# Attention over all 16 heads at once, a token tile in 24 chunks by ranges of queries and keys, 576 transposing sums for 640

## The chip, the cores and the metric

The kernel runs on one core of one Trainium2 chip. The metric is device microseconds (us) from the first to the last instruction of an execution; the runs are compared by their median. The engines are named as in the profile: PE multiplies matrices (PEld is its weight load), DVE is the vector engine, ACT the scalar engine with its function tables, POOL the general one (GpSimd), SP the queue that starts DMAs.

## The reference

Two layers over 4 x 1024 tokens of 256 channels, each an attention-like part plus a feed-forward part. Only the last layer's part is touched here. Its attention mixes, within one token and one head, the 64 channels with each other:

```python
Q = (x @ Wq + bq).reshape(b, s, H, C) * inv_sqrt_c      # H, C = 16, 64
K = (x @ Wk + bk).reshape(b, s, H, C)
V = (x @ Wv + bv).reshape(b, s, H, C)
scores = jnp.einsum('bshq,bshk->bshqk', Q, K)           # per token and head: 64 x 64
mask = jnp.triu(jnp.ones((C, C), dtype=bool), 1)        # query q sees keys k <= q
scores = jnp.where(mask, -inf, scores)
w = jax.nn.softmax(scores, axis=-1)
attn = jnp.einsum('bshqk,bshk->bshq', w, V).reshape(b, s, HID)
return attn @ Wo + bo
```

Its feed-forward part is down(silu(gate(x)) * up(x)) with 768 hidden channels.

## The kernel before

Routing, the recurrence with the shared experts, the routed experts and their combination take the first 1000 us. `attention_and_ffn` does the rest, 128 tokens (a tile, one token to a partition) at a time, 32 tiles. The first two tiles are written out, the others run in a hardware loop with two tiles to a pass (`unit_loop`). A tile is two units of 8 heads (`HU`), h = 0 and 1.

A unit computes for 8 heads all products q[i] k[j] with j <= i. Row x of its score tile holds the products whose query is x places behind the key: q[x + j] k[j] for all j. So one multiply of the query tile from x on with the whole key tile gives it. A row is stored in a frame of its own, with zeros in front, at its queries' places; hence the sum over all rows, query by query, is the sum over keys. `plan_chunks` cuts the 64 rows into 16 chunks of 4 rows: 2048 elements a partition in the first chunk down to 128 in the last, in the order blocks 0, 1, half of 3, 2, rest of 3 (a block is 16 queries). Each chunk goes through the engines like this:

- DVE, `products`: query times key (L1352). K lies in PSUM (`kp`). It waits until the chunk that held the same frames (`HELD_BY`, 4, 6 or 16 chunks back) has been summed.
- POOL: subtracts a bound of the query's maximum, m (L1244). m comes from running maxima and minima of K (two scans on DVE, L1368 and L1371) times the positive and the negative part of q (POOL, L1221, L1224, L1228).
- ACT: exp (L1315).
- DVE, `times_v`, three chunks later (`LAG`): times V, which lies in PSUM as `vp` (L1360).
- PE, `sum_den` and `sum_num`: every 128 columns (16 queries of 8 heads) of every row are transposed and added in PSUM (L1460), den from the exps and num from their products with V, one chunk later. These are the transposing sums: (16 + 12 + 8 + 4) x 4 = 160 of each in a unit, 640 in a tile.

Around them, tables of chunk numbers in each engine's program place the rest: the projections of K, Q and V for the next unit (PE, two matmuls by 512 columns low and high half and one for the bias, L1432, L1437, L1439, all into the one PSUM tile `work`), their copies out of `work` by ACT (`keep_k` L1261, `keep_q` L1267 to L1271, `keep_v` L1276) and into PSUM (`show_k` L1286, `show_v` L1291), the inverse of den (ACT, a logarithm and an exponential with a table load each, L1297 and L1299, then three steps on DVE, L1378, L1381, L1387), gate and up (PE L1448), silu (ACT L1304), their product (POOL L1233), the last products `down` (PE L1484, L1490) and the sum that makes the output row (DVE L1395).

Every engine works through its list in order; a waiting instruction holds up all behind it. A line of DVE's table reads:

```python
SCAN = ({4: 0, 5: 1}, {4: 0, 5: 1})
DIVIDE = ({10: 0, 12: 1, 13: 2}, {7: 0, 10: 1, 13: 2})
OUTPUT = (1, 6)
```

that is, in unit h after the multiplies of chunk c. PE's tables are `K_LOW` to `V_HIGH`, `UP` and `DOWN`; the last `down` stands at (1, 2).

Of the kernel before, what the change touches and what calls it, by code (L numbers as in the profile page):

```python
# [1057 lines left out]

def plan_chunks():

    out = []
    for a, rows, low, high in ((0, 4, 0, BLK), (1, 4, 0, BLK), (3, 4, 0, BLK // 2), (2, 4, 0, BLK), (3, 4, BLK // 2, BLK)):
        for r in range(low, high, rows):
            out.append((a, r, rows, C - a * BLK - r))
    return out


CHUNKS = plan_chunks()
NCH = len(CHUNKS)


def held_by(c):

# [14 lines left out]
def attention_and_ffn(nc, k, io, scratch):  # L1088
    with ExitStack() as ctx:
# [562 lines left out]
```

## Time and profile before

| | |
|---|---|
| median of 3 runs | 4177.27 us (4171.39 to 4180.08) |
| the profiled execution | 4178.75 us, its span 4177.0 us |
| mean granted PE clock | 0.955 (0.99 to 1.00 from 1100 us on) |
| busy, share of the span | PE 90%, PEld 79%, DVE 80%, ACT 48%, POOL 81% |
| first subtraction of the attention stage | 1027.72 us |

The profile's page names, for each group of instructions, the line, the engine, what it writes and reads, how often it came, its busy time and mean duration, and what ended the idle time before it. The trace answers closer questions: groups by shape in a stretch, who waited for whom, and the instructions in order of time. A duration in the trace overlaps a little with the next instruction of the same engine, so the step from start to start is what a row costs in a full queue.

### The profile page before, as it was taken

How to read it: one execution, taken by the hardware profiler on the slowest of the kernel's cores; microseconds unless marked ns; L12 is line 12 of the kernel's file. 1: busy time of each engine (PE TensorE's matmuls, PEld its weight loads, DVE VectorE, ACT ScalarE, POOL GpSimd, SP SyncE). 2: the span in 40 equal slices, each digit the busy share in tenths (PEclk: the TensorE clock that was granted, in tenths of full speed). 3: DMA queues.
4: the chain of work that ended last, by engine and by line, in shares of the span. 5: the costliest groups of instructions: out<-in, count | busy, mean ns of one | idle time of the engine just before them, and what ended most of it. 6: DMA issues, size and time to landing. Idle time of an engine off the chain costs nothing.

```text
span 4177.0 us, 79448 instructions
## 1 busy us (share of the span) xinstructions
PE 3751.8 (90%) x28097; PEld 3309.7 (79%) x28097; DVE 3323.2 (80%) x3965; ACT 2025.1 (48%) x2724; POOL 3375.8 (81%) x1756
## 2 busy tenths in 40 slices
PE   3592899966999999999999999999999999999999
PEld 2251788855888888888888888888888888888888
DVE  8537455547898898989888988889888989888887
ACT  1010333334555555555555555555555555555555
POOL 1677455523999899989898989989998999899987
PEclk7696999988999999999999999999999999999999
DMA  9221566675000000000000000000000000000000
GB/s 380 98 104 62 174 184 190 191 276 189 4 5 5 5 5 5 5 5 6 5 7 6 5 5 5 5 5 5 5 5 5 5 5 6 5 5 5 7 5 5
DMA packets 110649, 209.75 MB, mean 50 GB/s; under 512 B 16608, under 2 KB 77280, under 8 KB 110304
## 3 DMA queue, kind: packets, MB, share of 16 engines
q1 hardware_dynamic: 84192, 140.90, 10.4%
q0 software_dynamic: 21504, 59.93, 3.9%
q8 instruction: 231, 3.78, 0.4%
q10 hardware_dynamic: 4608, 4.20, 0.3%
q14 instruction: 114, 0.93, 0.1%
HBM read 183.34 MB, written 107.74 MB: 70 GB/s over the span
## 4 chain that ended last, share of the span: by engine, by line
POOL 40%; issue 30%; PE 4%; DVE 1%; ACT 0%; POOLq 0%; DMA 0%; ACTq 0%; DVEq 0%
POOL at_s L1244 35%; POOL at_m L1228 2%; POOL at_fall L1224 2%; PE at_den L1460 2%; PE at_num L1460 1%; POOL at_m L1221 1%; PE at_work L1432 0%; PE at_work L1437 0%; POOLq L1243 0%; DVE at_pv L1360 0%; PE at_misc L1490 0%; DVE at_s L1352 0%; PE at_work L1448 0%; ACT at_s L1315 0%; PE at_misc L1484 0%
## 5 line engine op out<-in xcount | busy, mean ns | idle before, releaser
L1244 POOL TENSOR_TENSOR at_s<-at_s,at_m 128x2048 f32<-128x2048 f32 (+15 forms) x1024 | 2549.3, 2525 | 169.2 <-DVE at_s L1352 169.1
L1315 ACT ACTIVATE at_s<-at_s 128x2048 f32<-128x2048 f32 (+15 forms) x1024 | 1133.8, 1112 | 1259.8 <-POOL at_s L1244 1255.3
L1352 DVE TENSOR_TENSOR at_s<-at_q,at_kp 128x2048 f32<-128x2048 f32 (+15 forms) x1024 | 1311.3, 1281 | 370.7 <-PE at_den L1460 356.7
L1460 PE MATMUL at_den<-k_ident,at_s 128*128 128x128 f32 x10240 | 1300.8, 274 | 79.9 <-ACT at_s L1315 52.5
L1360 DVE TENSOR_TENSOR at_pv<-at_s,at_vp 128x2048 f32<-128x2048 f32 (+15 forms) x1024 | 1312.2, 1282 | 15.4 <-ACT at_s L1315 3.5
L1460 PE MATMUL at_num<-k_ident,at_pv 128*128 128x128 f32 x10240 | 1287.4, 273 | 0.0
L1460 PEld LDWEIGHTS at_num<-k_ident,at_pv 128*128 128x128 f32 x10240 | 1164.0, 141 | 149.4 <-issue 127.7
L1460 PEld LDWEIGHTS at_den<-k_ident,at_s 128*128 128x128 f32 x10240 | 1161.8, 142 | 107.7 <-ACT at_s L1315 58.6
L699 POOL DMA_INDIRECT picked<-moe_yo,moe_row x256 | 245.7, 960 | 206.0 <-DVE moe_row L793 146.9
L140 POOL DMA_INDIRECT slot_x<-e_xn,e_slot x192 | 213.7, 1113 | 151.7 <-DVE e_slot L368 88.2
L721 PE MATMUL moe_gu<-moe_xT,moe_w 128*128 128x128 f32 x2048 | 274.9, 277 | 0.2 <-DVE moe_xT L810 0.2
L1432 PE MATMUL at_work<-k_region,at_xT 128*128 128x512 f32 x390 | 217.5, 641 | 57.9 <-DVE at_k_low L1371 45.2
L721 PEld LDWEIGHTS moe_gu<-moe_xT,moe_w 128*128 128x128 f32 x2048 | 250.3, 193 | 2.3 <-DVE moe_xT L810 0.6
L760 ACT ACTIVATE moe_gate<-moe_gu 128x128 f32<-128x128 f32 x256 | 70.9, 277 | 327.0 <-PE moe_gu L721 323.3
L1437 PE MATMUL at_work<-k_region,at_xT 128*128 128x512 f32 x390 | 209.3, 619 | 0.0
L712 PE MATMUL moe_tr<-k_ident,moe_x 128*128 128x128 f32 x512 | 100.8, 279 | 107.7 <-DMA moe_x<-slot_x 107.4
L1448 PE MATMUL at_work<-at_xT,k_region 128*128 128x128 f32 x1536 | 192.5, 275 | 0.3 <-ACT at_v L1276 0.3
L804 DVE TENSOR_TENSOR moe_hid<-moe_gate,moe_gu 128x128 f32<-128x128 f32 x256 | 73.6, 287 | 149.3 <-ACT moe_gate L760 147.0
L712 PEld LDWEIGHTS moe_tr<-k_ident,moe_x 128*128 128x128 f32 x512 | 69.0, 142 | 145.9 <-DMA moe_x<-slot_x 117.8
L1448 PEld LDWEIGHTS at_work<-at_xT,k_region 128*128 128x128 f32 x1536 | 181.6, 192 | 0.6 <-ACT at_v L1276 0.6
L728 PE MATMUL moe_yp<-moe_w,moe_hid 128*128 128x256 f32 x512 | 153.5, 382 | 0.3 <-DVE moe_hid L804 0.3
L810 DVE COPY moe_xT<-moe_tr 128x256 f32<-128x256 f32 x256 | 108.4, 424 | 55.5 <-PE moe_tr L712 51.5
(235 smaller groups left out, 3204.2 us busy)
## 6 DMA issues: line engine op xcount, KB each, us to landing
moe_w<-experts SPq DMA_DIRECT2D x256, 384.0 KB
slot_x<-k_region SPq DMA_DIRECT2D x16, 2144.0 KB, 25.1
moe_x<-slot_x SPq DMA_DIRECT2D x256, 134.0 KB, 2.3
cmb_y<-picked SPq DMA_DIRECT2D x32, 768.0 KB, 7.9
at_xT<-xT SPq DMA_DIRECT2D x33, 128.0 KB, 2.0
e_x<-u SPq DMA_DIRECT2D x4, 1024.0 KB, 9.3
picked<-moe_yo,moe_row POOLq DMA_INDIRECT x256, 3.2
xT<-cmb_xT ACTq DMA_DIRECT2D x32, 128.0 KB, 5.8
```

The lines of the kernel that those rows point to most:

```text
L140: nc.gpsimd.indirect_dma_start(scratch["slot_x"], bass.IndirectOffsetOnAxis(ap=k.slot[:, n, j:j + 1], axis=0), k.xn[:, n, :], None).then_i ...
L699: pool.indirect_dma_start(scratch["picked"], bass.IndirectOffsetOnAxis(ap=row[i % 2][:, j:j + 1], axis=0), yo[j][:], None).then_inc(y_out[ ...
L712: ins = nc.tensor.transpose(tr[j % 2][:, c, :], xr[:, j, c * P:(c + 1) * P], k.ident[:])
L721: ins = nc.tensor.matmul(gu[j % 2][:, s, :], w[j][:, (2 * s + c) * P:(2 * s + c + 1) * P], xT[j][:, c, :], start=(c == 0), stop=(c == DC - 1))
L1244: nc.gpsimd.tensor_tensor(part(s_all, c), part(s_all, c), by_query(m[h][:], c), ALU.subtract).then_inc(sub_done, 1)
L1315: nc.scalar.activation(part(s_all, c), part(s_all, c), ACT.Exp, scale=C ** -0.5).then_inc(exp_done, 1)
L1352: v.tensor_tensor(part(s_all, c), by_query(q[h][:], c), by_key(kp[:], c), ALU.mult).then_inc(mult_done, 1)
L1360: v.tensor_tensor(part(pv_all, c), part(s_all, c), by_key(vp[:], c), ALU.mult).then_inc(pv_done, 1)
L1432: nc.tensor.matmul(work[:], xT[u][:, 0, :], wqkv[which][:, 0, half * 512:half * 512 + 512], start=True, stop=False)
L1437: nc.tensor.matmul(work[:], xT[u][:, 1, :], wqkv[which][:, 1, half * 512:half * 512 + 512], start=False, stop=False)
L1448: ins = nc.tensor.matmul(work[:, (2 * s + h) * P:(2 * s + h + 1) * P], w[:, c, tile * P:(tile + 1) * P], xT[u][:, c, :], start=(c == 0), s ...
L1460: ins = nc.tensor.matmul(dst[:, b * P:(b + 1) * P], buf[:, at:at + P], k.ident[:], start=(x == 0 and b == 0), stop=False, is_transpose=Tru ...
```

## The change

One unit of 16 heads and half of the queries takes the place of one unit of 8 heads and all queries. `RANGE` is 32: a tile has a triangle of queries and keys 0 to 31 (chunks 0 to 7), a rectangle of queries 32 to 63 against keys 0 to 31 (chunks 8 to 15) and a triangle of queries and keys 32 to 63 (chunks 16 to 23). Query range 0 (chunks 0 to 7) and range 1 (8 to 23) have a `den` and a `num` each. A block is 8 queries of 16 heads, again 128 columns. Triangle chunks have 4 rows of 32, 28, 24, 20, 16, 12, 8 and 4 queries by 16 heads, 2048 down to 256 elements; rectangle chunks are 4 keys against 32 queries, 2048 elements, with the key operand read as 16 heads repeated 32 times. Sums: 80 in a triangle, 128 in the rectangle, 288 of each kind, 576 in a tile. The frames give way to rings of whole slots, 6 for scores and 4 for products with V. K is projected and scanned for both heads' halves before Q; `keep_k` copies each half into a near and a far tile (keys 0 to 31, 32 to 63). The projections are no longer split, and every table of places is new.

```diff
+RANGE = C // 2
+HALF = RANGE * H
+BLK = 8
+NB = RANGE // BLK
+ROWS = 4
+PREFIX = (3 * H, 7 * H)
+WIDTH = ((RANGE + 3) * H, 7 * H + HALF)
...
+NTRI = 2 * NB
+NCH = 3 * NTRI
+S_RING, PV_RING = 6, 4
...
+        def by_row(ap):
+
+            return bass.AP(tensor=ap.tensor, offset=ap.offset, ap=[ap.ap[0], ap.ap[1], [H, RANGE], [1, H]])
...
         def by_key(x, c):
 
-            a, r, rows, n = CHUNKS[c]
-            return view(x, [[0, rows], [1, n * HU]])
+            if is_rect(c):
+                return view(x, [[H, ROWS], [0, RANGE], [1, H]], (c - NTRI) * ROWS * H)
+            return view(x, [[0, ROWS], [1, triangle(c)[1]]])
...
+                for t in pv_slot:
+                    nc.gpsimd.memset(t[:], 0.0).then_inc(padded, 1)
...
+                for t in s_slot:
+                    nc.vector.memset(t[:], 0.0).then_inc(zeroed, 1)
...
-                MAXIMA = ({11: 0, 13: 1, 14: 2}, {7: 0, 10: 1, 14: 2})
-                GATED = (1, 15)
...
+                MAXIMA_HERE, MAXIMA_NEXT = {4: 0, 5: 1, 6: 2}, {19: 0, 20: 1, 21: 2}
+                GATED = 13
...
-                KEEP_K, KEEP_Q, KEEP_V = (1, 1), (6, 6), (10, 10)
-                KEEP_UP = {(1, 0): 0, (1, 11): 1, (1, 13): 2}
-                SHOW_V, SHOW_K, SUMS, SILU = (0, 0), (13, 13), (2, 3), (1, 14)
...
+                SHOW_V, SHOW_K_FAR, SHOW_K_NEXT = {1: 0, 17: 1}, 13, 21
+                KEEP_Q1, KEEP_V1, KEEP_Q0, KEEP_V0 = 2, 6, 18, 20
+                SUMS_PAST, SUMS_HERE = 3, 10
+                KEEP_UP, SILU = {7: 0, 9: 1, 11: 2}, 12
+                KEEP_K = {12: 0, 16: 1}
...
+                def products(t, c):
+
+                    if c in (0, NTRI):
+                        dve.wait_ge(q_out, t * 2 + (1 + unit_of(c)))
+                    if c in (0, 2 * NTRI):
+                        dve.wait_ge(kp_ready, t * 2 + (1 + c // (2 * NTRI)))
+                    wait(dve, den_done, count(t, c - S_RING))
+                    wait(dve, pv_done, count(t, c - S_RING))
+                    multiply(part(s_slot, c), by_query(q[unit_of(c)][:], c), by_key(kp[:], c), c).then_inc(mult_done, 1)
...
-                SCAN = ({4: 0, 5: 1}, {4: 0, 5: 1})
-                DIVIDE = ({10: 0, 12: 1, 13: 2}, {7: 0, 10: 1, 13: 2})
-                OUTPUT = (1, 6)
...
+                SCAN = {14: (0, 0), 15: (0, 1), 17: (1, 0), 18: (1, 1)}
+                DIVIDE_PAST, DIVIDE_HERE = {5: 0, 6: 1, 7: 2}, {12: 0, 13: 1, 16: 2}
+                OUTPUT = 11
...
+                DOWN_HERE, DOWN_PAST = {18: 0, 19: 1, 20: 2, 21: 3, 22: 4}, {8: 5, 9: 6}
...
+                    if c == 0:
+                        pe.wait_ge(v_out, t * 2 + 1)
+                        project(t, u, 0, 1)
+                    elif c == 5:
+                        pe.wait_ge(q_out, t * 2 + 2)
+                        project(t, u, 2, 1)
+                    elif c == 6:
+                        pe.wait_ge(v_out, t * 2 + 2)
+                        up(u, 0)
+                    elif c in (8, 10):
+                        pe.wait_ge(up_out, t * NUP + (c - 6) // 2)
+                        up(u, (c - 6) // 2)
+                    elif c == 11:
+                        pe.wait_ge(up_out, t * NUP + 3)
+                        project(t + 1, 1 - u, 1, 0)
+                    elif c == 15:
+                        pe.wait_ge(scanned, t * 4 + 6)
+                        project(t + 1, 1 - u, 1, 1)
+                    elif c == 17:
+                        pe.wait_ge(scanned, t * 4 + 8)
+                        project(t + 1, 1 - u, 0, 0)
+                    elif c == 19:
+                        pe.wait_ge(q_out, t * 2 + 3)
+                        project(t + 1, 1 - u, 2, 0)
```

On PE a chunk c is the sums of den, then what stands in this list, then the sums of num for c - 1, then a step of `down`.

What the tables move shows best in the engines' lists. DVE before, in the unit of heads 8 to 15, around the sum of the output row (L1395; L1352 is a product, L1360 a multiply by V):

```order
L1352 TENSOR_TENSOR at_s<-at_q,at_kp 128x4x320
L1360 TENSOR_TENSOR at_pv<-at_s,at_vp 128x4x416
L1395 TENSOR_TENSOR at_out_sb<-at_misc,at_x 128x256
L1352 TENSOR_TENSOR at_s<-at_q,at_kp 128x4x288
L1360 TENSOR_TENSOR at_pv<-at_s,at_vp 128x4x384
L1378 TENSOR_TENSOR at_den<-at_den,at_inv 128x512
```

and of the change, chunks 10 to 14 (L1419 is the output row's sum, L1402 and L1405 are steps of the division, L1391 is a scan):

```order
L1167 TENSOR_TENSOR at_s<-at_q,at_kp 128x4x512
L1168 TENSOR_TENSOR at_pv<-at_s,at_vp 128x4x64
L1167 TENSOR_TENSOR at_s<-at_q,at_kp 128x4x512
L1167 TENSOR_TENSOR at_pv<-at_s,at_vp 128x4x512
L1419 TENSOR_TENSOR at_out_sb<-at_misc,at_x 128x256
L1167 TENSOR_TENSOR at_s<-at_q,at_kp 128x4x512
L1167 TENSOR_TENSOR at_pv<-at_s,at_vp 128x4x512
L1402 TENSOR_TENSOR at_den<-at_den,at_inv 128x512
L1167 TENSOR_TENSOR at_s<-at_q,at_kp 128x4x512
L1167 TENSOR_TENSOR at_pv<-at_s,at_vp 128x4x512
L1405 SCALAR_TENSOR_TENSOR at_log_den<-at_den,at_inv 128x512
L1167 TENSOR_TENSOR at_s<-at_q,at_kp 128x4x512
```

The sum now stands among multiplies of 4 x 512 elements, two chunks behind the sums of chunk 9 in which PE has its last step of `down`. PE before, in the unit of heads 8 to 15, chunks 0 to 3 (L1432, L1437 and L1439 are a projection):

```order
L1460 MATMUL at_den<-k_ident,at_s 128x128 x16
L1432 MATMUL at_work<-k_region,at_xT 128x512
L1437 MATMUL at_work<-k_region,at_xT 128x512
L1439 MATMUL at_work<-k_bias,k_part_rows 128x512
L1460 MATMUL at_num<-k_ident,at_pv 128x128 x4
L1460 MATMUL at_den<-k_ident,at_s 128x128 x16
L1460 MATMUL at_num<-k_ident,at_pv 128x128 x16
L1460 MATMUL at_den<-k_ident,at_s 128x128 x16
L1460 MATMUL at_num<-k_ident,at_pv 128x128 x16
```

and of the change, chunks 15 to 18 (L1458 and L1459 are a projection, first the second half of K, then Q; L1480 is a transposing sum):

```order
L1480 MATMUL at_den<-k_ident,at_s 128x128 x16
L1458 MATMUL at_work<-k_region,at_xT 128x512 x2
L1459 MATMUL at_work<-k_bias,k_part_rows 128x512
L1480 MATMUL at_num<-k_ident,at_pv 128x128 x16
L1480 MATMUL at_den<-k_ident,at_s 128x128 x16
L1480 MATMUL at_num<-k_ident,at_pv 128x128 x16
L1480 MATMUL at_den<-k_ident,at_s 128x128 x16
L1458 MATMUL at_work<-k_region,at_xT 128x512 x2
L1459 MATMUL at_work<-k_bias,k_part_rows 128x512
L1480 MATMUL at_num<-k_ident,at_pv 128x128 x16
L1480 MATMUL at_den<-k_ident,at_s 128x128 x12
L1480 MATMUL at_num<-k_ident,at_pv 128x128 x16
```

A K projection that stood behind the first den of a unit now stands behind 16 sums of den and 16 of num for every chunk of the rectangle.

## Rows read from the trace of the kernel before

**Rows 1.** Busy time in stages: stretch, its length, each engine's busy time, clock, DMA
```profile
3000.00:4000.00 1000.00, 963.30 (x7602) 871.70 (x7601) 875.92 (x763) 560.28 (x615) 911.64 (x397) 0.99 0.02 5
```

**Rows 2.** Waits from 1200 to 4100 us: waiter, releaser, total us, times, longest
```profile
DVE at_s L1352 <- PE at_den L1460: 339.8, 205, 3.4
POOL at_s L1244 <- DVE at_s L1352: 159.2, 143, 2.1
```

**Rows 3.** POOL in order of time, first subtractions of a unit: start, us, what
```profile
3034.63 28.66 POOL L1244 TENSOR_TENSOR at_s<-at_s,at_m 128x2048 f32<-128x2048 f32 x8 [1.43 <-DVE at_s L1352]
...
4016.29 28.64 POOL L1244 TENSOR_TENSOR at_s<-at_s,at_m 128x2048 f32<-128x2048 f32 x8 [1.41 <-DVE at_s L1352]
...
4112.09 28.64 POOL L1244 TENSOR_TENSOR at_s<-at_s,at_m 128x2048 f32<-128x2048 f32 x8 [1.41 <-DVE at_s L1352]
```

**Rows 4.** PE in order of time behind the loop's back edge
```profile
2007.87 1.31 PE L1460 MATMUL at_den<-k_ident,at_s 128*128 128x128 f32 x10 [2.21 <-issue]
2010.91 1.54 PE L1460 MATMUL at_den<-k_ident,at_s 128*128 128x128 f32 x6 [1.73 <-issue]
```

**Rows 5.** PE in order of time, a projection and two full sets of sums
```profile
3044.32 1.02 PE L1432 MATMUL at_work<-k_region,at_xT 128*128 128x512 f32 x2
...
3046.25 0.60 PE L1460 MATMUL at_num<-k_ident,at_pv 128*128 128x128 f32 x4
...
3047.55 1.91 PE L1460 MATMUL at_den<-k_ident,at_s 128*128 128x128 f32 x16
3049.30 1.91 PE L1460 MATMUL at_num<-k_ident,at_pv 128*128 128x128 f32 x16
```

**Rows 6.** Groups by shape, 1200 to 4100 us, POOL: busy us, mean ns, idle before
```profile
L1244 POOL TENSOR_TENSOR at_s<-at_s,at_m 128x2048 f32<-128x2048 f32 x59 | 270.0, 4577 | 41.2 <-DVE at_s L1352 41.2
L1244 POOL TENSOR_TENSOR at_s<-at_s,at_m 128x1024 f32<-128x1024 f32 x60 | 142.6, 2376 | 41.2 <-DVE at_s L1352 41.2
L1221 POOL TENSOR_TENSOR at_m<-at_k_top,at_m 128x512 f32<-128x512 f32 x59 | 92.0, 1559 | 22.3 <-ACT at_fall L1271 22.3
L1228 POOL TENSOR_TENSOR at_m<-at_m,at_fall 128x512 f32<-128x512 f32 x59 | 76.2, 1292 | 0.0
L1233 POOL TENSOR_TENSOR at_hid<-at_hid,at_gu_sb 128x768 f32<-128x768 f32 x30 | 54.9, 1829 | 67.3 <-ACT at_hid L1304 67.3
```

**Rows 7.** DVE: two multiplies in order of time, then groups by shape, 1200 to 4100 us
```profile
3080.96 2.29 DVE L1352 TENSOR_TENSOR at_s<-at_q,at_kp 128x2048 f32<-128x2048 f32 x1 [3.44 <-PE at_den L1460]
3083.16 0.81 DVE L1360 TENSOR_TENSOR at_pv<-at_s,at_vp 128x640 f32<-128x640 f32 x1
...
L1352 DVE TENSOR_TENSOR at_s<-at_q,at_kp 128x256 f32<-128x256 f32 x59 | 24.3, 411 | 0.0
L1368 DVE TENSOR_TENSOR_SCAN at_k_top<-k_region,at_work 128x512 f32<-128x512 f32 x59 | 71.7, 1215 | 5.6 <-ACT at_k L1261 5.6
L1395 DVE TENSOR_TENSOR at_out_sb<-at_misc,at_x 128x256 f32<-128x256 f32 x29 | 12.1, 419 | 0.0
```

**Rows 8.** ACT: exp and two copies by shape, then an inverse in order of time
```profile
L1315 ACT ACTIVATE at_s<-at_s 128x2048 f32<-128x2048 f32 x59 | 113.1, 1917 | 310.4 <-POOL at_s L1244 310.4
L1261 ACT COPY at_k<-at_work 128x512 f32<-128x512 f32 x59 | 34.2, 580 | 97.8 <-PE at_work L1439 97.8
L1267 ACT COPY at_q<-at_work 128x512 f32<-128x512 f32 x59 | 34.2, 580 | 12.9 <-PE at_work L1439 11.5
...
3052.79 1.28 ACT L1297 ACT_TABLE_LOAD   x1
3056.53 2.74 ACT L1315 ACTIVATE at_s<-at_s 128x1536 f32<-128x1536 f32 x2
```

**Rows 9.** The start of the attention stage in order of time
```profile
1002.88 1.76 DVE L1175 MEMSET at_s<- 128x2048 f32 x1 [4.89 <-PEq L885]
1009.29 2.07 PE L1432 MATMUL at_work<-k_region,at_xT 128*128 128x512 f32 x2 [10.99 <-DMA at_xT<-xT]
1016.53 1.60 PE L1432 MATMUL at_work<-k_region,at_xT 128*128 128x512 f32 x2 [3.04 <-DVE at_k_low L1371]
```

More of the change, by code:

```diff
@@ L1364, in scan, with times_v @@
+                def times_v(t, c):
+                    dve.wait_ge(exp_done, count(t, c))
+                    if c in (0, 2 * NTRI):
+                        dve.wait_ge(vp_ready, t * 2 + (1 + c // (2 * NTRI)))
+                    wait(dve, num_done, count(t, c - PV_RING))
+                    multiply(part(pv_slot, c), part(s_slot, c), by_key(vp[:], c), c).then_inc(pv_done, 1)
+                def scan(t, half, step):
                     flat = lambda x: x[:].rearrange("p h c -> p (h c)")
+                    cols = slice(half * HALF, (half + 1) * HALF)
@@ L1416, in unit @@
+                        if c in DIVIDE_HERE:
+                            divide(t, 0, DIVIDE_HERE[c])
+                        if c == OUTPUT and not first(t):
                             output(t - 1)
-                for step in range(2):
-                    scan(0, step)
-                unit_loop(dve, unit)
+                for half in range(2):
+                    for step in range(2):
+                        scan(0, half, step)
+                tile_loop(dve, tile)
                 for c in range(NCH - LAG, NCH):
-                    times_v(2 * NT - 1, c)
+                    times_v(NT - 1, c)
@@ L1423, in _ @@
                 for step in range(3):
[L1424 removed]
+                    divide(NT - 1, 1, step)
                 output(NT - 1)
@@ L1454, in sum_rows @@
-                def sum_rows(dst, buf, c):
-                    a, r0, rows, width = CHUNKS[c]
-                    for x in range(a * BLK + r0, a * BLK + r0 + rows):
-                        for b in range(a, NB):
-                            at = s_row(x) + (b - a) * P
+                    cols = slice(half * HALF, half * HALF + HALF)
+                    for c in range(DC):
+                        nc.tensor.matmul(work[:], xT[u][:, c, :], wqkv[which][:, c, cols], start=(c == 0), stop=False)
@@ new lines, in tile @@
+                def tile(t, u):
+                    for c in range(NCH):
+                        sum_den(t, c)
+                        prepare(t, u, c)
+                        if c:
+                            sum_num(t, c - 1)
+                        elif not first(t):
+                            sum_num(t - 1, NCH - 1)
+                        if c in DOWN_PAST and not first(t):
+                            down(t - 1, DOWN_PAST[c])
+                        if c in DOWN_HERE:
+                            down(t, DOWN_HERE[c])
@@ L1557 @@
+                tile_loop(pe, tile)
+                sum_num(NT - 1, NCH - 1)
+                down(NT - 1, 5)
+                down(NT - 1, 6)
 class Shared:
```

409 lines of the change are left out of this document (176 added, 233 removed).

## The prediction

> **What bounds the kernel now.** I read the busy time by stage first: over 1000 us of the attention stage PE is busy 963, POOL 912, DVE 876 and ACT 560 us, so three engines are close to full, and PE is the fullest [rows 1]. The waits say who holds whom: in 2900 us DVE stands 340 us at the product of queries and keys until PE's sum over an earlier chunk has freed the buffer, and POOL then stands 159 us for that product [rows 2]. PE itself has only short gaps. So a token tile takes as long as PE needs for it. How long that is, three starts of POOL on the same chunk show: 4016.29 - 3034.63 = 981.66 us for ten tiles, 98.2 each, and 95.8 from 4016.29 to 4112.09, inside one pass of the loop [rows 3]. The other tile of a pass then takes 100.5; most of the 4.7 us more are PE's, which stands 2.21 and 1.73 us in its first sums behind the loop's back edge [rows 4].
>
> **The change, engine by engine.** A transposing sum costs 1.75/16 = 0.109 us, from start to start [rows 5]. PE loses 640 - 576 = 64 of them in a tile, 7.0 us; the 18 matmuls of the projections, the 24 of gate and up and the 14 of the last products stay. PE's work is 0.963 x 98.2 = 94.6 us a tile [rows 1]; it becomes 87.6.
> POOL's elements stay: before 2 x 17,408, now 2 x 9,216 + 8 x 2,048, both 34,816. Its subtraction costs (4577 - 2376)/1024 = 2.15 ns an element and 0.18 us each [rows 6], less 0.04 us of overlap (eight in a row take 28.64 us, against 28.9 by this line [rows 3]). 24 in place of 32 give 78.1 in place of 79.1 us; with two times three operations on the row maxima (1.56, 1.56, 1.29) and the gated product (1.83) [rows 6] POOL needs 88.3 us.
> DVE's next instruction starts 2.20 us after a multiply of 2048 that takes 2.29 [rows 7]; with 0.41 us for 256 the step is 0.07 us + 1.04 ns an element. 48 multiplies in place of 64 save 1.1 us; with four scans (1.13), six steps of the division on 512 elements (0.60 by this line) and the output row's sum (0.3) DVE needs 84.3 us [rows 7]. ACT copies K into two tiles in 2 x 0.4 us where one copy of 0.58 stood, and stays far from full. SP's loads and stores keep their places in the tile, and DMA is busy 0.02 of the time [rows 1]: nothing.
> If only sums counted, the tile would fall from 98.2 to POOL's 88.3 us. The waits decide, so I follow one tile, in us from POOL's first subtraction, each step from the rows named.
>
> **Chunks 0 to 8.** exp(1) ends at 10.3, ACT then shows V, and DVE, which has come to its first value multiply at 6.7, starts it at 10.8. exp(3) ends at 16.2, the logarithm, exponential and two table loads of the last tile's denominators take 3.8 [rows 8], so the inverse is there at 20.0. From there DVE has 0.6 + 0.6 + 1.4 + 0.6 + 0.3 + 1.1 + 0.6 + 2.2 = 7.5 us of work until the first rectangle's product is done, at 27.6. POOL was ready for it at 25.2: **2.4 us** lost. (ACT stands 3.6 and 2.1 us in its queue at chunks 6 and 7, until PE's V projection and its first gate product are there; both lie under the wait of POOL and the subtraction of 8.)
> **The output row.** DVE adds the last tile's output after chunk 11, at 38.1. That waits for PE's last `down`, placed behind the sums of chunk 9, and the subtraction of 9 (to 36.8) and its exp (to 38.7) come first: den(9), num(8) and the last 4 matmuls end at 43.6. DVE idles 5.5 us. The same sum waits for nothing today [rows 7]: it comes four chunks after the last `down`.
> **The rectangle.** From 44.0 DVE has to the product of chunk 18: 11 multiplies of 2048 (24.2), one of 1792 and one of 1536 (3.6), three division steps (1.8), three scans (3.4), and 1.8 idle before the third scan: PE's second K projection stands behind num(13), which waits for DVE's chunk 13, and lands at 75.1. That is 34.8 us, to 78.9. POOL would take 28.4 from 45.8 (five 4.53, one 3.98, the gated product) and be ready at 74.2: **4.8 us**. The next product comes 4.7 us later (multiply, scan, product) against POOL's 3.4: **1.3 us**.
> **The last triangle.** The scan ends at 82.2, but PE gets to the Q projection only at 84.4, after num(15) and den(17); it takes 1.9 [rows 5], ACT's three copies 1.6, so the maxima start at 88.0 with POOL ready at 86.6: **1.4 us**. The V projection ends at 95.3, ACT waits in its queue before exp(21) and shows the next K at 97.3, DVE's product is done at 99.7 and POOL has run dry at 98.3: **1.4 us**.
> Together 88.3 + 11.3 = 99.6 us; with the roundings of the single steps the period comes out at 99.7. PE's back edge no longer costs 4.7 us: PE arrives 4.7 late in chunk 0, has slack until chunk 8, and delays the inverse by 1.6. The memory fills at the start are six of DVE with 2240 or 2496 elements in place of two with 2048 (1.76 each [rows 9]): +10 us. The second half of K must be projected and scanned before Q: 1016.53 - 1009.29 = 7.2 us more [rows 9]. The end takes 15 us after the last tile's period. Sum: first subtraction 1027.7 + 17 = 1045, 32 x 99.7 = 3190, 15 back edges of 1.6 = 24, end 15, less 3 in the first tile, which has no output row to wait for: a span of 4271, 4273 us as the profiled execution counts it (its own time was 4178.75 for a span of 4177.0; the median is 4177.27). I forecast **4271 us**, 2.2% slower.
>
> **The one price that no row shows** is DVE's multiply on the rectangle: the key operand lies in PSUM and is read as 16 words, 32 times over, with output and query in runs of 16. Bounds: a read from PSUM at a stride of 64 words costs ACT nothing (580 against 580 ns [rows 8]), one from SBUF costs POOL 1559 against 1292, a factor of 1.21 [rows 6]. I take no cost, since the nearest row is the one from PSUM, and a run of 16 is much gentler than a stride. A gain has no source: the elements are the same. [...]
>
> **The rivals.** *Faster: the output row comes free in time.* If PE ran ahead, so that its last `down` were over when DVE asks, the 5.5 us would go, and with them what DVE owes POOL in the rectangle. Then only 2.4 + 1.4 + 1.4 us are lost, 93.6 with the roundings, 4271 - 32 x 6.1 = 4076 us; with no loss but the first, 90.7 and 3983. For it: PE has 7 us less to do, and the sum never waits now. Against: den(9) cannot start before exp(9), and POOL's four subtractions before that are 4.5 each. It decides from where DVE's idle time between chunks 11 and 18 is 3 us less than my 7.3, since at 96.8 a tile the kernel is even. Chance 0.24, with all ways in which my waits overlap more than I have them.
> *No change:* the losses come to 8.5 us in place of 11.4, and the tile's 96.8 plus the start give 4178 again. 0.04.
> *The rectangle's multiply is slow:* at 1.21 it takes 2.76 us. 12 of them lie on DVE's stretches that POOL waits for: 12 x 0.47 = 5.6 us a tile, 4271 + 181 = 4452 us. 0.10.
> *The change does not do what it says:* the sums could be as many as before; the listing above shows 16 for a chunk of the rectangle, so I give it nothing.
>
> **How the numbers follow.** The forecast has 0.62; its own range is 4210 to 4330, two us a tile either way. Slower by over 0.2% (about what a measurement of this kernel can tell from no change): 0.62 + 0.10 and 0.02 for a loss too small to be my case, 0.74. Faster 0.22, the same 0.04. The range leaves out the slow multiply and the lower half of the faster rival: 4110 to 4350.
>
> **What would show it.** In the profile after: 18,432 matmuls of den and num in all; POOL's first subtractions of a tile 99 to 101 us apart; DVE's add of the output row waiting about 5 us for PE; POOL waiting for DVE's product at chunks 8, 16 to 19 and 0, some 9 us a tile, and DVE hardly waiting for PE's den any more; PE busy under 0.90 of the stage; a rectangle's multiply at 2.29 us. I am wrong if POOL's wait for DVE stays under 7 us a tile, or if the multiply takes over 2.4 us.

## The result and the profile after

The changed kernel takes 4335.66 us (median of 4 runs, 4335.0 to 4336.95), the kernel before 4175.17 us on the same chip (4 runs): a ratio of 1.038, 95% interval 1.037 to 1.040. That is 160 us slower; 94 were forecast. The profiled execution has a span of 4333.7 us, and all times below are from such spans.

Busy time of one stretch of the attention stage (length, PE, PE's weight loads, DVE, ACT, POOL, granted clock, DMA), beside [rows 1]:

```profile
3000.00:4000.00 1000.00, 873.81 (x6602) 781.62 (x6659) 828.20 (x577) 523.90 (x528) 862.81 (x302) 0.98 0.02 5
```

No engine is full any more: PE fell from 963 to 874, POOL from 912 to 863, DVE from 876 to 828. DVE's add of the output row comes once a tile, and its starts give the tile's time:

```profile
1186.95 0.42 DVE L1419 TENSOR_TENSOR at_out_sb<-at_misc,at_x 128x256 f32<-128x256 f32 x1 [7.27 <-PE at_misc L1512]
...
3849.31 0.42 DVE L1419 TENSOR_TENSOR at_out_sb<-at_misc,at_x 128x256 f32<-128x256 f32 x1 [5.68 <-PE at_misc L1512]
```

26 tiles lie between: (3849.31 - 1186.95) / 26 = 102.4 us each, against 98.2 before [rows 3] and 100.5 forecast (99.7 and half a back edge of 1.6). POOL is busy 0.863 x 102.4 = 88.4 us of it, as forecast; the rest is waiting. The waits of DVE and POOL from 1300 to 4250 us, 29 tiles (waiter, releaser, total us, times, longest), beside [rows 2]:

```profile
DVE at_out_sb L1419 <- PE at_misc L1512: 195.1, 28, 7.4
POOL at_s L1248 <- DVE at_s L1168: 177.9, 145, 2.7
POOL at_s L1248 <- DVE at_s L1167: 142.9, 86, 2.5
DVE at_pv L1168 <- ACT at_s L1327: 141.3, 44, 4.2
DVE at_s L1168 <- ACT at_kp L1297: 88.2, 29, 3.1
POOL at_m L1228 <- ACT at_fall L1282: 79.0, 29, 3.6
DVE at_k_top L1391 <- ACT at_k_far L1268: 49.1, 29, 1.7
DVE at_den L1402 <- ACT at_inv L1311: 38.6, 29, 1.4
```

DVE's wait for PE's sum, the longest of [rows 2], is gone. In its place DVE waits for the output row (7.0 us a tile) and for four of ACT's results, and POOL waits for DVE (177.9 + 142.9) / 29 = 11.1 us a tile and for ACT 2.7. (The profile puts the first of the four down to an exp. In the tile below that exp is over at 2991.90, ACT's copy of V at 2996.16, and DVE starts at 2996.24: it is the copy.) POOL in order of time, one tile; the bracket is what it lost:

```profile
2985.40 17.23 POOL L1248 TENSOR_TENSOR at_s<-at_s,at_m 128x2048 f32<-128x2048 f32 x5 [1.37 <-DVE at_s L1168]
...
3013.08 18.10 POOL L1248 TENSOR_TENSOR at_s<-at_s,at_m 128x2048 f32<-128x2048 f32 x4 [2.50 <-DVE at_s L1167]
3033.62 4.56 POOL L1248 TENSOR_TENSOR at_s<-at_s,at_m 128x2048 f32<-128x2048 f32 x1 [2.43 <-DVE at_s L1167]
3038.61 4.59 POOL L1248 TENSOR_TENSOR at_s<-at_s,at_m 128x2048 f32<-128x2048 f32 x1 [0.43 <-DVE at_s L1167]
...
3054.62 4.57 POOL L1248 TENSOR_TENSOR at_s<-at_s,at_m 128x2048 f32<-128x2048 f32 x1 [0.60 <-DVE at_s L1168]
3059.34 4.03 POOL L1248 TENSOR_TENSOR at_s<-at_s,at_m 128x1792 f32<-128x1792 f32 x1 [0.16 <-DVE at_s L1168]
3066.10 3.45 POOL L1248 TENSOR_TENSOR at_s<-at_s,at_m 128x1536 f32<-128x1536 f32 x1 [2.73 <-DVE at_s L1168]
3070.80 2.92 POOL L1248 TENSOR_TENSOR at_s<-at_s,at_m 128x1280 f32<-128x1280 f32 x1 [1.26 <-DVE at_s L1168]
3075.61 1.56 POOL L1228 TENSOR_TENSOR at_m<-at_k_top,at_m 128x512 f32<-128x512 f32 x1 [1.89 <-ACT at_fall L1282]
...
3087.32 14.84 POOL L1248 TENSOR_TENSOR at_s<-at_s,at_m 128x2048 f32<-128x2048 f32 x4 [1.37 <-DVE at_s L1168]
```

These are chunks 0, 8, 12, 13, 16, 17, 18, 19, the maxima and the next tile's chunk 0: 2.50 + 2.43 + 0.43 + 0.60 + 0.16 + 2.73 + 1.26 + 1.89 + 1.37 = 13.4 us where I had 11.3. In 16 of 30 tiles the maxima's wait is about 3.5; in 6 of these 16 chunk 12 loses only 0.75. So the sum is 15.0 in 10 tiles, with 103.5 us from start to start, and 13.4 in the other 20, with 101.9. On average POOL loses 13.9 us, and 88.4 + 13.9 = 102.3 is the tile's time to 0.1 us. So two losses are larger than forecast: chunk 12, and the maxima.

The reason for both is in PE's rows. In order of time, behind its last sums of chunk 7:

```profile
3019.65 3.37 PE L1480 MATMUL at_den<-k_ident,at_s 128*128 128x128 f32 x16 [2.26 <-ACT at_s L1327]
3022.81 2.25 PE L1468 MATMUL at_work<-at_xT,k_region 128*128 128x128 f32 x16
3024.89 0.60 PE L1480 MATMUL at_num<-k_ident,at_pv 128*128 128x128 f32 x4
...
3029.69 1.03 PE L1512 MATMUL at_misc<-k_region,at_attnT 128*128 128x256 f32 x4
```

and the granted clock of short stretches around it and around a later one:

```profile
3014.00:3019.00 5.00, 3.38 (x31) 3.14 (x29) 5.00 (x4) 1.90 (x2) 5.00 (x2) 1.00 0.01 3
3019.60:3023.00 3.40, 3.35 (x17) 3.35 (x18) 3.40 (x2) 0.80 (x1) 3.40 (x2) 0.56 0.00 0
...
3165.00:3170.00 5.00, 2.84 (x26) 2.60 (x24) 4.94 (x3) 1.73 (x2) 2.26 (x2) 1.00 0.00 0
3170.10:3173.70 3.60, 3.52 (x17) 3.52 (x18) 3.60 (x4) 2.08 (x2) 2.34 (x2) 0.53 0.00 0
```

PE stood 2.26 us, and the clock granted then is 0.56, near the lower level (1.2 of 2.4 GHz): 16 sums take 3.37 us where they take 1.91 [rows 5], the gate product 2.25, and the last `down` ends 1.9 us later than I had it, with DVE waiting for it. At 3170, after a pause of 2.34 us behind chunk 16, it happens again, ahead of the query projection. In the tile before, the same pause of 2.34 us was followed by sums at full clock: it is not the pause alone that decides. Counted over 30 tiles, slow sums follow 24 of the 30 pauses before chunk 8 (2.3 us each) and 16 of the 30 behind chunk 16 (2.34), and none of the 104 pauses of 1.2 to 1.8 us in this run. Every tile has at least one such fall of the clock, and 10 of the 30 have both.

### The profile page after: what moved, and what is told of

It is laid out like the page before. It is cut to its first block and busy times, and to the rows that moved or that the text cites. A ratio compares the mean times of both kernels' runs of the same rounds, so it can differ in the third digit from the quotient of the medians.

```text
span 4333.7 us, 72473 instructions
## 1 busy us (share of the span) xinstructions
PE 3614.3 (83%) x25862; PEld 3152.8 (73%) x26054; DVE 3282.8 (76%) x3459; ACT 1986.1 (46%) x2535; POOL 3343.3 (77%) x1502
## 5 line engine op out<-in xcount | busy, mean ns | idle before, releaser
L1248 POOL TENSOR_TENSOR at_s<-at_s,at_m 128x2048 f32<-128x2048 f32 (+7 forms) x768 | 2513.2, 3291 | 351.8 <-DVE at_s L1168 196.0
L1327 ACT ACTIVATE at_s<-at_s 128x2048 f32<-128x2048 f32 (+7 forms) x768 | 1083.6, 1415 | 928.0 <-POOL at_s L1248 925.8
L1480 PE MATMUL at_num<-k_ident,at_pv 128*128 128x128 f32 x9216 | 1167.0, 278 | 304.7 <-DVE at_pv L1167 264.7
L1480 PEld LDWEIGHTS at_num<-k_ident,at_pv 128*128 128x128 f32 x9216 | 1047.7, 143 | 419.5 <-DVE at_pv L1167 311.5
L1480 PE MATMUL at_den<-k_ident,at_s 128*128 128x128 f32 x9216 | 1174.5, 279 | 107.4 <-ACT at_s L1327 85.1
L1480 PEld LDWEIGHTS at_den<-k_ident,at_s 128*128 128x128 f32 x9216 | 1069.2, 144 | 150.7 <-ACT at_s L1327 101.2
L1168 DVE TENSOR_TENSOR at_pv<-at_s,at_vp 128x2048 f32<-128x2048 f32 (+7 forms) x512 | 690.2, 1348 | 162.3 <-ACT at_s L1327 155.7
L1168 DVE TENSOR_TENSOR at_s<-at_q,at_kp 128x2048 f32<-128x2048 f32 (+7 forms) x512 | 687.7, 1344 | 102.8 <-ACT at_kp L1297 102.8
L1167 DVE TENSOR_TENSOR at_pv<-at_s,at_vp 128x2048 f32<-128x2048 f32 x256 | 583.8, 2280 | 0.0
L1167 DVE TENSOR_TENSOR at_s<-at_q,at_kp 128x2048 f32<-128x2048 f32 x256 | 582.8, 2277 | 0.0
L1458 PE MATMUL at_work<-k_region,at_xT 128*128 128x512 f32 x784 | 374.1, 600 | 29.8 <-DMA at_xT<-xT 21.5
L1458 PEld LDWEIGHTS at_work<-k_region,at_xT 128*128 128x128 f32 x784 | 135.2, 193 | 128.7 <-issue 94.9
```

Of the source, the lines that this page charges most:

```text
L1167: return nc.vector.tensor_tensor(by_row(out), by_row(other), keys, ALU.mult)
L1168: return nc.vector.tensor_tensor(out, other, keys, ALU.mult)
L1248: nc.gpsimd.tensor_tensor(part(s_slot, c), part(s_slot, c), by_query(m[unit_of(c)][:], c), ALU.subtract).then_inc(sub_done, 1)
L1327: nc.scalar.activation(part(s_slot, c), part(s_slot, c), ACT.Exp, scale=C ** -0.5).then_inc(exp_done, 1)
L1458: nc.tensor.matmul(work[:], xT[u][:, c, :], wqkv[which][:, c, cols], start=(c == 0), stop=False)
L1480: ins = nc.tensor.matmul(dst[:, b * P:(b + 1) * P], buf[:, at:at + P], k.ident[:], start=(c in (0, NTRI) and x == 0 and b == 0), stop=Fals ...
```

## The experiments

Every run is compared with the kernel before on the same chip (4176 to 4180 us); "a tile" is from starts of the output row. The first four were predicted together.

**One: the output row two chunks later.**

```diff
-                OUTPUT = 11
+                OUTPUT = 13
```

> One number changed: DVE adds the last tile's output row behind chunk 13 in place of 11. Theory O (the output row's place is the mis-sized step): in the changed kernel DVE stands 7.0 us a tile at that sum until PE's last down is there, and POOL then waits 2.43 us at chunk 12 and part of the 4.0 us at chunks 18 and 19. PE's down ends some 7.5 us after DVE has finished chunk 11, and two chunks of DVE's work are 9 us, so the wait falls under 1 us and POOL's loss at chunk 12 under 0.3 us. Starts of a tile come 5 +-1.5 us closer than the 102.4 of now: 4335 - 31 x 5 = 4180 us (4135 to 4230). Rival L (other waits stand behind it: the scan of K's second half and the maxima wait for PE's projections): only the 2.4 us of chunk 12 come back, 4260 us or more, and the waits at chunks 18 to 20 grow. Rival N (DVE's wait costs nothing): within 10 us of 4335.

4238.2 us (4236.0 to 4240.1), 97 less than the changed kernel and between O's 4180 and L's 4260; 99.2 us a tile. The output row waits for nothing now, and POOL's 2.43 and 0.43 us at chunks 12 and 13 are gone. But only 3.2 of DVE's 7.0 us came back to the tile:

```profile
3073.45 0.70 DVE L1402 TENSOR_TENSOR at_den<-at_den,at_inv 128x512 f32<-128x512 f32 x1 [4.51 <-ACT at_inv L1311]
```

DVE arrived earlier at the division of unit 0 and stood 4.5 us there for ACT's inverse. POOL's 2.74 and 1.26 us at chunks 18 and 19 did not move: the output row had nothing to do with them. The maxima's wait is 1.88 us in 28 of 30 tiles, where it was 3.5 in 16. That is 0.75 us of the 3.2, and it comes from the clock, which falls behind chunk 16 in only 2 tiles; the other 2.5 are chunks 12 and 13.

**Two: K's second half, its scans and the query projection a chunk earlier.**

```diff
-                KEEP_Q1, KEEP_V1, KEEP_Q0, KEEP_V0 = 2, 6, 18, 20
+                KEEP_Q1, KEEP_V1, KEEP_Q0, KEEP_V0 = 2, 6, 17, 20
...
-                KEEP_K = {12: 0, 16: 1}
+                KEEP_K = {12: 0, 15: 1}
...
-                SCAN = {14: (0, 0), 15: (0, 1), 17: (1, 0), 18: (1, 1)}
+                SCAN = {14: (0, 0), 15: (0, 1), 16: (1, 0), 17: (1, 1)}
...
-                    elif c == 15:
+                    elif c == 14:
...
-                    elif c == 17:
+                    elif c == 16:
```

> The second half of K and the query projection come one chunk earlier: PE projects K's second half behind the denominators of chunk 14 and Q behind 16, ACT keeps them behind 15 and 17, DVE scans behind 16 and 17. Theory O: the output row's wait, earlier in the tile, is what makes DVE late; DVE's idle 1.7 us before the third scan goes and the maxima's wait of 1.9 to 3.5 us shrinks, but POOL mostly waits for DVE's products instead: 1 to 2 us a tile, 4275 to 4305 us. Rival P (PE's projections are the chain that sets the second half of a tile): the 1.7 us of DVE and the 2.7 us of the maxima come back in full, 4.4 us a tile, 4200 us. If an earlier projection only delays PE's sums, 4335 or more.

4335.9 us (4332.0 to 4340.4): nothing, where both theories had a gain. POOL's and ACT's rows say where it went:

```profile
3066.63 3.99 POOL L1248 TENSOR_TENSOR at_s<-at_s,at_m 128x1792 f32<-128x1792 f32 x1 [2.27 <-DVE at_s L1168]
...
3093.01 8.53 POOL L1248 TENSOR_TENSOR at_s<-at_s,at_m 128x2048 f32<-128x2048 f32 x2 [4.58 <-DVE at_s L1168]
```

```profile
3088.57 0.58 ACT L1287 COPY at_v<-at_work 128x512 f32<-128x512 f32 x1 [5.47 <-PE at_work L1459]
```

The loss moved from chunk 18 to 17 with the scan (2.73 us there, 2.27 here). The maxima wait for nothing, but ACT stands 5.5 us for PE's V projection, with the copy of the next K queued behind it, and POOL loses 4.58 us at chunk 0 in place of 1.37. The clock is part of the result too: PE's pause behind chunk 16 is 3.13 us here, and slow sums follow it, and the pause before chunk 8, in every tile.

**Three: ACT's shows and the inverse earlier.**

```diff
-                SHOW_V, SHOW_K_FAR, SHOW_K_NEXT = {1: 0, 17: 1}, 13, 21
-                KEEP_Q1, KEEP_V1, KEEP_Q0, KEEP_V0 = 2, 6, 18, 20
-                SUMS_PAST, SUMS_HERE = 3, 10
+                SHOW_V, SHOW_K_FAR, SHOW_K_NEXT = {0: 0, 17: 1}, 13, 20
+                KEEP_Q1, KEEP_V1, KEEP_Q0, KEEP_V0 = 2, 6, 18, 21
+                SUMS_PAST, SUMS_HERE = 1, 10
```

> ACT's two copies to PSUM that DVE waits for come one chunk earlier (V behind exp 0 in place of 1, the next near K behind exp 20 in place of 21, the next V's keep changes places with it), and the last tile's logarithm and inverse come behind exp 1 in place of 3. Theory: DVE's idle of 4.1 us before its first value product, 1.3 us before the division and 3.0 us before the next tile's first product go, and with them POOL's losses of 2.5 us at chunk 8 and 1.4 us at chunk 0: 3.5 to 4 us a tile, 4215 us (4195 to 4240). The output row's wait stays at 6 us or more, since PE's down hangs on POOL's subtraction of chunk 9 and moves with it. Rival (DVE's idle time at those places is made up later): under 1 us a tile, above 4305 us.

4213.8 us (4205.2 to 4225.9), as expected: 98.4 us a tile, 4.0 less. POOL loses nothing at chunks 8 and 0; the output row still waits 184.3 us in 27 tiles, 6.8 each, and the losses of chunks 12 to 19 stand.

**Four: the three together.**

> The three edits before, together. POOL's own work is 88.3 us a tile and PE's 87.6. Theory (POOL's 14 us of waits a tile all come from places in the order, none from the new division of work): with the waits gone POOL's need sets the tile, 90 to 93 us, 4335 - 31 x 11 = 3995 us (3950 to 4050), below the kernel before (4175). Rival Q (PE at 87.6 us of work and with a clock that drops after each pause is a bound of its own): 96 us or more a tile, 4135 us or more.

4063.3 us (4060.9 to 4069.5), 0.973 of the kernel before (0.971 to 0.974); 93.5 us a tile, between the two theories. Alone, one gave 97 us, three 122 and two nothing; together they gave 272, 53 more than the sum.

**Five: the pause before chunk 8 filled.**

```diff
                         wait(pe, newton, t * 6 + (3 * h - 4))
+                    for _ in range(20 if c == NTRI else 0):
+                        nc.tensor.matmul(den[1][:, 0:P], k.ident[:], k.ident[:], start=True, stop=True,
+                                         is_transpose=True, skip_group_check=True)
                     pe.wait_ge(exp_done, count(t, c))
```

> The changed kernel, and in each tile 20 transposes of the identity into the denominators' bank of unit 1 (free at that point, and overwritten by the sums that follow), in the stretch in which PE otherwise stands 2.26 us before the denominators of chunk 8. They add 2.2 us of work and stand on no chain. Theory G (the granted clock): after that pause PE's next sums and the gate product behind them take 5.4 us in place of 3.5, the granted clock being 0.76 in that stretch, and PE's last down, DVE's output row and POOL at chunk 12 are late by that much. Without the pause they take 3.5 to 3.7 us, DVE waits 5.2 to 5.6 us for the output row in place of 7.0, POOL loses 0.5 to 0.9 us at chunk 12 in place of 2.43, and 31 tiles x 1.9 us come back: 4275 us (4265 to 4290). Rival R (the sums are slow there for another reason, a buffer that is being written or read at the time): 4330 us or more, and den of chunk 8 still takes over 2.5 us. If the filler itself lands on the chain: slower than 4340.

4309.3 us (4304.3 to 4311.4), 26 less: PE does more, and the kernel is faster. At the place itself theory G holds, though its 4275 us were not reached:

```profile
2997.14 2.35 PE L1490 MATMUL at_den<-k_ident 128*128 128x128 f32 x20
2999.57 1.97 PE L1480 MATMUL at_den<-k_ident,at_s 128*128 128x128 f32 x16
3001.37 1.95 PE L1468 MATMUL at_work<-at_xT,k_region 128*128 128x128 f32 x16
...
3046.54 3.23 PE L1480 MATMUL at_num<-k_ident,at_pv 128*128 128x128 f32 x16 [2.34 <-DVE at_pv L1167]
```

The sums take 1.97 us, the output row waits 5.7 us (5.5 forecast), POOL loses 0.72 us at chunk 12. But the last row shows the slow sums behind the other pause, now in 22 of 30 tiles, where the changed kernel has 16, and there the maxima wait 3.55 us. On average 1.35 us are won at chunk 12 and 0.35 lost at the maxima. (The expectation of run eleven says "in every tile"; the trace has 22 of 30.)

**Six: K's second half earlier, the scans where they were.**

```diff
-                KEEP_K = {12: 0, 16: 1}
+                KEEP_K = {12: 0, 15: 1}
...
-                    elif c == 15:
+                    elif c == 14:
```

> As the second experiment, but DVE's scans and the query projection stay: only PE's projection of K's second half (behind the denominators of 14 in place of 15) and ACT's keep (behind exp 15 in place of 16) come earlier. Theory C (a chain of one chunk: POOL's subtraction, exp, ACT's keep, DVE's scan, DVE's product, POOL's next subtraction; it makes POOL wait 2.7 and 1.3 us behind chunk 17 however far ahead DVE was, and the second experiment moved both of its ends by one and so moved the wait from chunk 18 to 17): with two chunks between keep and scan the 2.7 and 1.3 us shrink to under 1.5 together and DVE's 1.7 us before the third scan go. The maxima's wait for Q's keep grows by what PE's order doesn't give, to 2.5 to 4 us. Net 1 to 3 us a tile: 4240 to 4305 us. Rival (these waits only stand in for the output row's lateness): 4325 us or more.

4229.9 us (4223.6 to 4232.9), 106 less than the changed kernel and a little better than theory C's range:

```profile
3001.04 3.46 POOL L1248 TENSOR_TENSOR at_s<-at_s,at_m 128x1536 f32<-128x1536 f32 x1 [0.95 <-DVE at_s L1168]
3005.75 2.92 POOL L1248 TENSOR_TENSOR at_s<-at_s,at_m 128x1280 f32<-128x1280 f32 x1 [1.25 <-DVE at_s L1168]
3010.56 1.56 POOL L1228 TENSOR_TENSOR at_m<-at_k_top,at_m 128x512 f32<-128x512 f32 x1 [1.88 <-ACT at_fall L1282]
```

and on PE, behind chunk 16:

```profile
3003.22 1.97 PE L1480 MATMUL at_num<-k_ident,at_pv 128*128 128x128 f32 x16 [1.26 <-DVE at_pv L1167]
```

Chunk 18 fell from 2.73 to 0.95 us and chunk 19 stayed. So the chain, a chunk longer at one end only, gives back 1.8 us of the tile's 3.4. The rest is the clock's: PE's pause behind chunk 16 is 1.26 us in place of 2.34, no slow sums follow it, and the maxima wait 1.9 us in every tile; and chunk 12 loses 2.3 us in only 10 of 30 tiles and 0.75 in the others. Theory C had no such term, so that the time came near its range is in part luck. With both ends moved (two) most of the loss moved to chunk 17.

**Seven: one, three and six together, the maxima one chunk later** (`MAXIMA_NEXT = {20: 0, 21: 1, 22: 2}`).

> The output row behind chunk 13, the shows and the last tile's inverse early, K's second half as in the run before with its scans where the changed kernel has them, and the next tile's maxima on POOL one chunk later (20 to 22). In the fourth run POOL still lost 0.7 at chunk 16, 2.3 at 17 and 1.0 at 18 a tile. Theory C: these go but for 1 us, the tile comes to 90 to 91.5 us against POOL's need of 88.3, 4063 - 31 x 2.5 = 3985 us (3960 to 4020). Rival Q (PE, with 87.6 us of work, is the next bound and its pauses cost clock): 4050 us or more.

4013.6 us (4009.4 to 4016.6), 0.961 (0.960 to 0.963) of before, inside theory C's range. What is left: DVE stands 129.1 us in 30 tiles for unit 0's inverse, and POOL loses 0.76, 0.16, 0.95, 1.25 and 0.41 us behind it, from chunk 16 on.

**Eight: 64 sums of zeros more a tile**, two behind each chunk of a triangle, from a cleared 128 x 128 tile; they add nothing to the output.

```diff
+                    for b in range(0 if is_rect(c) else 2):
+                        ins = nc.tensor.matmul(dst[:, b * P:(b + 1) * P], zero[:], k.ident[:], start=False,
+                                               stop=False, is_transpose=True, skip_group_check=True)
```

> The changed kernel with 64 transposing sums of a tile of zeros more a tile (two behind each chunk of a triangle, for denominators and numerators), so that PE has the 640 sums of the kernel before, 7.0 us a tile more than in the changed kernel. Theory W (the changed kernel waits in its order and PE is not its bound): PE's pauses before chunk 8 and behind chunk 16 take most of it, 0 to 1 us a tile, 4335 to 4370 us. Rival B (PE's number of sums still sets the tile, and the change's saving is in the 4335): 7.0 us a tile, 4550 us.

4379.6 us (4374.4 to 4382.4), 44 more: 1.4 us a tile of the 7.0 that they take, just above theory W's range and far from B's 4550. The sums that the change saves are worth little in the changed kernel. The 1.4 us are a net figure, though: the added sums also shorten PE's pauses, and the maxima wait over 3 us in only 7 of 30 tiles. Against the 100.3 us of run eleven, whose tiles have no slow sums, this run's tile of 103.6 is 3.3 us longer.

**Nine: the seventh with unit 0's division a chunk later** (`DIVIDE_HERE = {13: 0, 14: 1, 16: 2}`).

> The seventh run with one more move: DVE divides unit 0 behind chunks 13, 14 and 16 in place of 12, 13 and 16. In the seventh run DVE stood 4.9 us there for ACT's inverse (the logarithm comes behind exp 10), and POOL then lost 0.76, 0.16, 0.95, 1.25 and 0.41 us behind chunk 15, with 88.3 us of its own work in a tile of 92.1. Theory (DVE's lateness of 4.9 us is what POOL pays for behind chunk 15): the losses fall under 1 us, the tile comes to 88.5 to 89.5 us, 4014 - 31 x 3.1 = 3918 us (3890 to 3945). Rival (DVE's work between 16 and 19, 5.1 us a chunk with scans against POOL's 3.4 to 4.0, sets them whatever its lead, or PE at 87.6 us is now the bound): 3980 us or more.

3975.3 us (3974.6 to 3978.9), 0.952 (0.950 to 0.953) of before; better than the rival, short of the 3918. The busy time of a stretch:

```profile
2900.00:3900.00 1000.00, 952.87 (x7437) 857.22 (x7501) 927.72 (x650) 584.09 (x594) 971.94 (x341) 1.00 0.02 5
```

POOL is full at 0.972, with 91.0 us a tile. It still loses 1.25 and 0.40 us at chunks 19 and 20, and in every second tile 1.1 to 1.8 more at and ahead of chunk 18. DVE now waits 2.6 to 2.9 us before its first scan.

**Ten: the ninth with the eighth's 64 sums.**

> The ninth run with the 64 sums of zeros a tile of the eighth, so that PE has the 640 sums of the kernel before. In the changed kernel they cost 44 us in all, 1.4 us a tile of the 7.0 that they take. Theory W (the saving of sums is worth its full price only where PE is the engine that sets the tile): PE's need of 94.6 us passes POOL's 88.3, the tile comes to 95 to 97 us, 4100 to 4180 us, 180 to 260 above the ninth run, and within 2% of the kernel before. Rival: as in the eighth run, 40 to 80 us above the ninth.

4163.4 us (4162.1 to 4168.6), 188 above the ninth, 6.0 us a tile:

```profile
3000.00:4000.00 1000.00, 966.13 (x7653) 877.64 (x7713) 870.10 (x607) 545.65 (x554) 916.27 (x320) 1.00 0.02 5
```

PE and POOL are back at the shares of [rows 1], and the time is 0.997 (0.996 to 0.998) of the kernel before. The same 64 sums cost 44 us in one order of the work and 188 in the other (in this one the granted clock is 1.00 with and without them).

**Eleven: both pauses filled**, the fifth run with 20 such transposes into `den[0]` before the numerators of chunk 15, and ahead of them a wait until the division of unit 0 has read that bank.

> The fifth run with a second filler: 20 more transposes of the identity, into the denominators' bank of unit 0, which is free there, before the numerators of chunk 15, where PE otherwise stands 2.34 us for DVE's product with V. In the fifth run the pause before chunk 8 was gone and its sums back at 1.97 us, but the granted clock then fell behind this other pause in every tile (in the changed kernel in every second): the sums took 3.2 to 3.5 us there and POOL waited 3.56 us for Q's maxima. Theory G: with both pauses filled the sums behind the second take 2.0 us, POOL's wait for the maxima falls to 1.9 us, and 31 x 1.7 = 52 us come back from 4309: 4257 us (4245 to 4275), the time of the forecast. Rival R (the clock falls somewhere else in the tile, whatever is filled): 4295 us or more.

4268.7 us (4265.6 to 4272.3). The clock stays, and the tiles no longer differ:

```profile
3029.00:3033.00 4.00, 3.85 (x36) 3.61 (x34) 4.00 (x4) 2.08 (x2) 2.77 (x2) 1.00 0.02 4
```

```profile
3794.93 0.42 DVE L1419 TENSOR_TENSOR at_out_sb<-at_misc,at_x 128x256 f32<-128x256 f32 x1 [5.69 <-PE at_misc L1520]
3895.20 0.42 DVE L1419 TENSOR_TENSOR at_out_sb<-at_misc,at_x 128x256 f32<-128x256 f32 x1 [5.70 <-PE at_misc L1520]
```

100.3 us for every tile. At full clock the changed kernel takes nearly what I forecast for it, 4271; how far that is luck stands below.

**Twelve: the ninth with the silu behind exp 13 and the gated product behind chunk 14.**

> The ninth run with ACT's silu behind exp 13 in place of 12, and POOL's gated product behind chunk 14 in place of 13. In the ninth run DVE stood 2.6 to 2.9 us before the first scan of K, because ACT's keep of K's first half comes after the silu with its table load (2.1 us), and POOL then lost 1.25 and 0.41 us, in every second tile 0.94 to 1.4 us more, behind chunk 16. Theory (the lead that DVE takes into chunks 16 to 19 decides what POOL loses there): DVE's wait falls under 1 us, POOL's losses under 0.5 us, and a tile of 91.0 us comes to 88.8 to 89.8: 3975 - 31 x 1.7 = 3922 us (3905 to 3945). Rival (DVE's own 5.1 us a chunk there against POOL's 3.4 set them, its lead or not): 3960 us or more.

3971.1 us (3967.7 to 3972.9), 0.950 (0.949 to 0.951) of before: the rival's side. My reading of DVE's wait was wrong. ACT, then DVE:

```profile
3093.94 0.38 ACT L1268 COPY at_k_near<-at_work 128x256 f32<-128x256 f32 x1 [3.11 <-remote]
```

```profile
3094.71 1.22 DVE L1391 TENSOR_TENSOR_SCAN at_k_top<-k_region,at_work 128x512 f32<-128x512 f32 x1 [2.89 <-ACT at_k_far L1268]
```

With the silu gone from ahead of it, ACT itself waits 3.1 us: PE's K projection (3091.72 to 3093.9) comes no earlier, and DVE stands as long as before (73.4 us in 28 tiles, 76.9 in run nine). The later gated product also has a price: POOL now waits about 1 us for the silu in every second tile. Whether more lead for DVE would take away the 1.25 us of chunk 19 was therefore not tried.

## Why the prediction was right and where it was wrong

**Direction and bound: right.** PE is busy 0.874 x 102.4 = 89.5 us of a tile (87.6 forecast) and no longer sets it, POOL's work is the 88.3 us of the sum, and POOL's waits for DVE and ACT decide. Run eight shows it from one side, runs nine and ten from the other. The period that I gave as a sign, 99 to 101 us, was missed (101.9 and 103.5), as was the output row's wait of about 5 us (7.0). DVE's need (84.3 forecast) is 0.828 x 102.4 = 84.8. The start: POOL's first subtraction came at 1043.7, forecast 1045.

**The rectangle's multiply: right.** 2277 and 2280 ns in 230 of each, against 2275 and 2284 for a triangle's 2048 elements; groups by shape, mean ns behind the busy us:

```profile
L1167 DVE TENSOR_TENSOR at_s<-at_q,at_kp 128x2048 f32<-128x2048 f32 x230 | 523.6, 2277 | 0.0
...
L1168 DVE TENSOR_TENSOR at_s<-at_q,at_kp 128x2048 f32<-128x2048 f32 x58 | 131.9, 2275 | 88.2 <-ACT at_kp L1297 88.2
```

The rival of the slow multiply falls.

**Chunk 8, 19 and 0: right,** 2.50, 1.26 and 1.37 us for 2.4, 1.3 and 1.4; run three removed the first and the last at the price they were given.

**The output row: the step that failed first.** "den(9), num(8) and the last 4 matmuls end at 43.6. DVE idles 5.5 us." They end at 45.5 after POOL's first subtraction. I took every sum at [rows 5], the full clock, also those behind a pause of PE. The sign that they can be slow stood in my own rows: in [rows 4] 6 sums behind pauses of 2.21 and 1.73 us take 1.54 us, where 16 take 1.91 in [rows 5], and in the kernel before the granted clock of that stretch is the lower level:

```profile
2010.90:2012.45 1.55, 1.54 (x7) 1.55 (x8) 0.00 (x0) 0.00 (x0) 1.55 (x1) 0.50 0.00 0
```

I read there only the idle time. DVE waited 7.0 us on average, and the 4.8 us that POOL was to lose in the rectangle and up to chunk 18 are 2.43 + 0.43 + 0.60 + 0.16 + 2.73 = 6.35, and 6.0 on average. Run five measured the term without the fall: DVE waits 5.7 us, and the five losses are 0.72 + 0.43 + 0.61 + 0.17 + 2.74 = 4.7.

**The back edge: a like size, wrong cause.** I gave every second tile 1.6 us for PE's late start in chunk 0. The tiles do differ by 1.6 (103.5 and 101.9), but the longer ones are 10 of 30, those in which the clock falls at both places and not at one. With the clock held (eleven) all tiles are alike, and the back edge costs nothing; the tile takes 100.3 in place of 99.7 us, 19 us in all, so that two errors of mine, 24 us too much and 19 too little, nearly cancel there. That run eleven meets 4271 within 3 us is in this part luck.

**The sum.** Without the falls of the clock behind the two pauses the changed kernel is 4335.7 - 4268.7 = 67 us faster; the forecast's error is 65. This is the term that the prediction left out.

**What the waits hang on: half right.** I let the output row's idle time run on into chunk 18 and the maxima, so the even case and the faster rival rested on it. Run one shows that it pays for chunks 12 and 13 only, and that the next wait, the inverse of unit 0, stood ready behind it. Of the 2.73 us of chunk 18, 1.8 come from PE's projection of K's second half and the keep behind it (six), which I had named as one cause of two. The output row is not the other (one); what the remaining 0.95 us hang on no run shows. The faster rival (4076 by the output row alone) was not to be had by that move, which gives 4238; it took three (four, 4063).

## What to carry to other kernels

When work is taken from the fullest engine, sum what the others need, then walk one pass and ask at each wait what else will be late by nearly as much: one move gave 0 to 4.0 us of a tile, five together gave 11.4. About 2 of the 11.4 (102.4 - 100.3) are the clock's, which no longer falls. A step moved with both ends of its chain moved the wait and removed 0.9 us of it (chunks 17 to 19 lost 4.15 us, then 3.25); the chain made longer at one end removed 1.8, so lengthen the chain at one end. And an engine that stops being the bound begins to pause: price its work on a chain behind a pause at the slower clock as well, and keep that as a bound of the range. When you compare runs that differ in one move, count the falls of the clock too, since a move that changes a pause changes them (one, two, six and eight).

## What was not expected of the hardware

The clock can fall inside a stage in which PE is busy 0.87 of the time, behind a pause of 2.3 us, and 16 sums then take 2.8 to 3.6 us in place of 1.97. The same pause did it in one tile and not in the next, and with one pause filled the fall came behind the other in 22 of 30 tiles in place of 16. Filling both gave back 67 of the 160 us that the change lost. The Trainium skill, "TensorE: Matmul & The Clock Gate", section "HAM oscillation — how this bites in real kernels", describes such falls where PE waits on DMA; here the waits were for exp and for a multiply.

Transposes alone can hold the clock: in run eleven's second place 20 transposes of the identity stand where the pause was, with transposes before and behind them, and the granted clock of the stretch above is 1.00. The Trainium skill, "TensorE: Matmul & The Clock Gate", says in "Part 4: PE-mode transpose" that a transpose "doesn't count as PE-busy the same way". Runs five and eleven do not agree, and the measurement decides.
